# A graph network and a gated expert layer: one expert unit instead of two beside the finishing stage, loop bodies of sixteen groups, a new order in the second edge loop

## The chip, the cores and the metric

The kernel runs on one core of a Trainium2 chip. The metric is the device time of one execution in microseconds. The kernel before takes 12083.16 us, the median of three runs (12081.11 to 12085.84).

## The reference, cut to what matters

There are 12500 nodes of 256 features. A graph attention layer (GATv2, four heads of 64) runs over 200000 edges and a self loop for each node; then each node goes through four expert networks (256 to 512 to 256 with GELU), mixed by gates that a second, small graph attention (four heads of 4 values) computes over 131072 edges.

```python
s = leaky_relu(x_l[src] + x_r[dst] + e_feat)            # first graph
alpha = einsum('ehc,hc->eh', s, att)
ex = exp(alpha - segment_max(alpha, dst)[dst])
h = segment_sum(ex / (segment_sum(ex, dst)[dst] + 1e-16) * x_l[src], dst) + bias
x = x + (layernorm(x) + silu(h))
...
e = leaky_relu(a_src[src] + a_dst[dst])                 # second graph, on z = layernorm(x)
ee = exp(e - segment_max(e, dst)[dst])
agg = segment_sum(ee / (segment_sum(ee, dst)[dst] + 1e-16) * h[src], dst) + b_gat
scores = layernorm(agg).reshape(M, 4, 4).mean(1)        # two best experts of four, softmax
for ei in range(4):
    out = out + g[ei] * (gelu(z @ W1[ei] + b1[ei]) @ W2[ei] + b2[ei])
```

## The kernel before, in words

Nodes lie in 98 blocks of 128, handled as 49 pairs. Edges are sorted by target block into tiles of 128; four tiles make a group (GROUP). The first graph has 439 groups, the second 305. The stages follow each other: sorting of the edges and node projections (0 to 2717 us), the first edge loop (to 7597), the finishing stage over the 49 pairs (to 8675), a short passage in which VectorE builds the gate rows, the second edge loop (8741 to 11748), the gates, and the mixing of the experts' outputs.

Each engine has its own program, and all waits are written by hand as semaphore counts. In an edge loop an engine runs `body(t, ...)` for each group t; the body works on group t and on its neighbours t-1, t+1 and t+2, and within an engine everything goes in the order of the body. The bodies are unrolled: the first UNROLL groups are written out, then a hardware loop (`Fori`) runs with UNROLL bodies in each pass, then the rest is written out (`run_groups` L147 and `run_all` L126 for the first loop, `run_units` L1684 for the second). `Step` (L98) turns a group number into buffer indices. A record buffer `rec` holds the indices of a group; SyncE's `load` fills it ahead (L894, L1708). GpSimd gathers source rows from DRAM (L916, L1730) and, beside the first loop, scatters the second graph's records (`pool_scatter2`, L615): four columns of 32 for each group.

An expert unit is one expert for one pair of node blocks: `unit_hidden` (L1631, first layer, sixteen products at L1638), `unit_gelu` (L1653, ScalarE), `unit_output` (L1643, second layer, products at L1649), `unit_store` (L1663). There are 4 x 49 = 196 units. Experts 0 and 1 (NODE_EXPERTS) run beside the finishing stage, experts 2 and 3 (LOOP_EXPERTS) in the bodies of the second loop at the places SPOTS = (0, 2, 4, 6) of eight.

In the second loop TensorE's body goes: masked scores of tiles 0 and 1 (L1766), first layer of the unit, product of the maxima of group t-1 (`edge_max`, L1777), masked scores 2 and 3, transpositions of the one-hots of t+2 (L1743), second layer, aggregate of t-1 (L1786), sums of t+2 (L1753), transposition of the scores of t+1 (L1760). VectorE's body takes the maxima of the four tiles (`tile_max`, L1942), with the steps of the neighbours between: `shift` (L1886), `weighted` (L1937, the rows times their weights, which the aggregate waits for), `maximum`, `max_low` (L1985, last ahead of `edge_max`), `onehots` (L1881), `add_new`, and `turn` (L1930), the copy of the transposed scores that TensorE's next body starts with. ScalarE's body: store of the unit before, GELU of this unit, `weights` of t-1 (exponent of what `shift` made), copy of the one-hots. In the first loop the copy is L1162 and `shift` is L1110.

In the finishing stage ScalarE's body for pair q is: exponent (L1319), copy of the mean (L1307), GELU of the unit of pair q-1 (L1659), tanh (L1325), store, copies of the transposed node rows (L1332, L1333), GELU of the second unit, copy of the gate scores (L1338), store of the second unit. VectorE's L1463 waits for the exponent, TensorE's L1384 are the transpositions of the new rows and L1355 those of the mean.

## Time and profile before

| | |
|---|---|
| profiled execution | 12083.36 us |
| its span | 12081.7 us |
| granted TensorE clock, mean | 0.84 of 2.4 GHz |
| VectorE busy | 8883.6 us (74%) |
| TensorE busy, products | 8347.7 us (69%) |
| GpSimd busy | 5757.1 us (48%) |
| ScalarE busy | 3988.0 us (33%) |
| packets of queues 14 and 8, "instruction" | 525 (4.30 MB) and 34 (0.56 MB) |

PE is TensorE, PEld its weight loads, DVE VectorE, ACT ScalarE, POOL GpSimd, SP SyncE. A line L12 is line 12 of the kernel. In a timeline a bracket behind a row is the idle time of the engine just before it and what ended it; "issue" is idle time that no wait in the profile explains. TensorE's clock has two levels, 1.0 and 0.5 of 2.4 GHz; a stretch's number is their mean. A float32 product is recorded as two passes, so a layer of a unit shows sixteen.

### The profile page before, as it was taken

How to read it: one execution, taken by the hardware profiler on the slowest of the kernel's cores; microseconds unless marked ns; L12 is line 12 of the kernel's file. 1: busy time of each engine (PE TensorE's matmuls, PEld its weight loads, DVE VectorE, ACT ScalarE, POOL GpSimd, SP SyncE). 2: the span in 40 equal slices, each digit the busy share in tenths (PEclk: the TensorE clock that was granted, in tenths of full speed). 3: DMA queues.
4: the chain of work that ended last, by engine and by line, in shares of the span. 5: the costliest groups of instructions: out<-in, count | busy, mean ns of one | idle time of the engine just before them, and what ended most of it. 6: DMA issues, size and time to landing. Idle time of an engine off the chain costs nothing. (4 is left out here: it accounts for less than half of the span.)

```text
span 12081.7 us, 195117 instructions
## 1 busy us (share of the span) xinstructions
PE 8347.7 (69%) x47889; PEld 6504.4 (54%) x47889; DVE 8883.6 (74%) x27680; ACT 3988.0 (33%) x12972; POOL 5757.1 (48%) x6036
## 2 busy tenths in 40 slices
PE   0000057708999989899898999788777777776654
PEld 0000023306777777777777777677666666665542
DVE  7788777718888888888888888555455555557777
ACT  0000001105555555555555555444333333321100
POOL 0377777775777777776333333000033333334432
PEclk9999976659999999999999999899877777775555
DMA  2011123312222222222222223222311111110026
GB/s 76 5 13 12 13 53 74 76 24 73 76 77 77 78 76 76 78 77 77 76 77 78 76 76 78 73 73 73 64 19 18 18 18 19 18 17 8 8 33 229
DMA packets 952191, 681.62 MB, mean 56 GB/s; under 512 B 554650, under 2 KB 876947, under 8 KB 951120
## 3 DMA queue, kind: packets, MB, share of 16 engines
q0 software_dynamic: 210816, 281.76, 10.9%
q1 hardware_dynamic: 617542, 274.81, 8.8%
q10 hardware_dynamic: 123274, 120.20, 3.0%
q14 instruction: 525, 4.30, 0.1%
q8 instruction: 34, 0.56, 0.0%
HBM read 524.16 MB, written 152.05 MB: 56 GB/s over the span
## 5 line engine op out<-in xcount | busy, mean ns | idle before, releaser
L916 POOL DMA_INDIRECT wide<-xl_table,rec x1756 | 1705.8, 971 | 1763.5 <-PE bank L992 1196.4
L1730 POOL DMA_INDIRECT wide<-gate_table,rec x1220 | 1151.6, 944 | 1906.6 <-PE bank L1786 1243.9
L572 POOL DMA_INDIRECT records<-staged_rec,staged_slot x1563 | 1670.8, 1069 | 504.7 <-issue 462.5
L1065 ACT ACTIVATE wide<-wide,weight 128x65 f32<-128x65 f32 x7024 | 1782.0, 339 | 14.2
L640 POOL DMA_INDIRECT records<-staged_rec,staged_slot x1024 | 1046.0, 1021 | 333.2 <-issue 305.2
L946 PE MATMUL bank<-wide 128*128 128x256 f32 x3512 | 1182.1, 419 | 2.0 <-ACT attrT L1040 0.9
L1167 DVE TENSOR_REDUCE tmax<-bank 128x4 f32<-128x512 f32 x1756 | 1093.8, 682 | 9.5 <-PE bank L972 3.3
L500 PE MATMUL bank<-arena,ones 128*128 128x98 f32 x4 | 1.5, 470 | 1572.7 <-DVE arena L427 1572.7
L948 PE MATMUL bank<-we_store,attrT 76*128 76x256 f32 x3512 | 1070.3, 386 | 0.0
L992 PE MATMUL bank<-wide 128*128 128x277 f32 x3512 | 1057.1, 425 | 2.2 <-ACT wide L1065 2.2
L1766 PE MATMUL bank<-scoreT,select 92*128 92x128 bf16 x4880 | 572.6, 276 | 538.1 <-DVE scoreT L1930 435.2
L1638 PE MATMUL bank<-arena,wide 128*128 (+1 forms) x3136 | 894.1, 448 | 0.0
L500 PEld LDWEIGHTS bank<-arena,ones 128*128 128x128 f32 x4 | 1.0, 310 | 1573.4 <-DVE arena L427 1327.1
L1942 DVE TENSOR_REDUCE tmax<-bank 128x4 f32<-128x512 f32 x1220 | 808.7, 684 | 14.6 <-PE bank L1766 5.9
L1057 ACT ACTIVATE weight<-shifted 128x16 f32<-128x16 f32 x439 | 94.9, 216 | 2159.7 <-DVE shifted L1110 2159.7
L1638 PEld LDWEIGHTS bank<-arena,wide 128*128 128x128 f32 x3136 | 716.0, 233 | 126.2
L948 PEld LDWEIGHTS bank<-we_store,attrT 76*128 76x128 f32 x3512 | 685.9, 195 | 99.9
L1766 PEld LDWEIGHTS bank<-scoreT,select 92*128 92x128 bf16 x4880 | 384.7, 122 | 656.7 <-issue 451.9
L992 PEld LDWEIGHTS bank<-wide 128*128 128x128 f32 x3512 | 660.4, 199 | 116.2 <-issue 3.0
L972 PE MATMUL bank<-scoreT,select 92*128 92x128 bf16 x7024 | 639.4, 226 | 105.0 <-DVE tmax L1167 100.6
L465 DVE TENSOR_TENSOR_SCAN arena<-arena 128x320 f32<-128x320 f32 (+4 forms) x784 | 656.5, 879 | 50.3 <-DVE arena L461 0.2
L946 PEld LDWEIGHTS bank<-wide 128*128 128x128 f32 x3512 | 591.3, 197 | 183.7 <-ACT attrT L1040 69.3
(305 smaller groups left out, 18322.0 us busy)
## 6 DMA issues: line engine op xcount, KB each, us to landing
wide<-xr_table SPq DMA_DIRECT2D x878, 128.0 KB
y_table<-wide ACTq DMA_DIRECT2D x196, 256.0 KB
arena<-y_table SPq DMA_DIRECT2D x49, 1024.0 KB, 8.3
records<-staged_rec,staged_slot POOLq DMA_INDIRECT x2587
wide<-xl_table,rec POOLq DMA_INDIRECT x1756
wide<-gate_table,rec POOLq DMA_INDIRECT x1220, 2.4
records<-wide SPq DMA_DIRECT2D x4, 4170.5 KB, 25.9
rec<-records SPq DMA_DIRECT2D x439, 38.0 KB, 2.8
```

The source lines that it names most:

```text
L572: nc.gpsimd.indirect_dma_start(out=out_rows, out_offset=bass.IndirectOffsetOnAxis(ap=staged_slot[0:r, o, j:j + 1], axis=0), in_=staged_rec ...
L640: nc.gpsimd.indirect_dma_start(out=out_rows, out_offset=bass.IndirectOffsetOnAxis(ap=staged_slot[:, 0, j:j + 1], axis=0), in_=staged_rec2[ ...
L916: nc.gpsimd.indirect_dma_start(out=tab[:, o, j * g.row:j * g.row + g.width], out_offset=None, in_=xl_table, in_offset=bass.IndirectOffsetO ...
L946: nc.tensor.matmul(dst, ohT[:, o, j, :], trow[:, t.half, p * FEAT:(p + 1) * FEAT], start=True, stop=False)
L948: last = nc.tensor.matmul(dst, attrT[:, o, :], we_sb[:, j, :], start=False, stop=p not in ROWS_ON_PE)
L992: last = nc.tensor.matmul(AGG[p][:, 0:g.acc], oh[:, o, j, :], tab[:, o, j * g.row + HEADS:(j + 1) * g.row], start=(j % 2 == 0), stop=(j % ...
L1065: last = nc.scalar.activation(row, row, ACT.Copy, scale=weight[:, j * HEADS + h:j * HEADS + h + 1])
L1167: nc.vector.tensor_reduce(tmax[:, j, :], MASKED[j % 2][:, :].rearrange("p (h e) -> p h e", h=HEADS), AX.X, ALU.max).then_inc(s.m_read, 1)
L1638: last = nc.tensor.matmul(into[half][:, (c % 2) * 2 * P:(c % 2 + 1) * 2 * P].rearrange("p (t n) -> p t n", t=2), w[:, r, c * P:(c + 1) * P ...
L1730: nc.gpsimd.indirect_dma_start(out=tab2[:, o, j * g.width:(j + 1) * g.width], out_offset=None, in_=gate_table, in_offset=bass.IndirectOffs ...
L1766: last = nc.tensor.matmul(MASKED[j % 2][:, h * P:(h + 1) * P], select[:, j * HEADS + h, :], scoreT[:, t.half, :], start=True, stop=True)
L1942: nc.vector.tensor_reduce(tmax[:, j, :], MASKED[j % 2][:, :].rearrange("p (h e) -> p h e", h=HEADS), AX.X, ALU.max).then_inc(s.m_read, 1)
```

## The change

One expert (0) instead of two runs beside the finishing stage, three run in the second loop, at nine places of sixteen groups. UNROLL goes from 8 to 16 for both edge loops; the record buffers stay eight (RECS), and the scatter beside the first loop does two chunks in each pass. In the second loop TensorE multiplies out the maxima of group t in its own body, behind the sums and ahead of the scores' transposition; the aggregate of t-1 goes ahead of the unit's second layer, and the transpositions go ahead of masks 2 and 3. VectorE does `shift` and the one-hots (now of t+2 instead of t+3) at the head of its body and `weighted` ahead of the third tile maximum. ScalarE's body is not changed.

```diff
--- before.py
+++ after.py
@@ -39,10 +39,11 @@
 ROWS = SPLIT + GROUP * BITS
 MARK = float(2 ** 23)
 OUTSIDE = float(2 ** 23 + 2 ** 14)
-NODE_EXPERTS, LOOP_EXPERTS = (0, 1), (2, 3)
+NODE_EXPERTS, LOOP_EXPERTS = (0,), (1, 2, 3)
 ROWS_ON_PE = (1,)
 SLOTS = 4
-UNROLL = 8
+UNROLL = 16
+RECS = 8
 SLOPE = 0.2
 EPS = 1.0e-5
 
@@ -106,8 +107,8 @@
         self.uses = k * (UNROLL // SLOTS) + o // SLOTS
         self.half = o % 2
         self.half_uses = k * (UNROLL // 2) + o // 2
-        self.rec = o % UNROLL
-        self.rec_uses = k + o // UNROLL
+        self.rec = o % RECS
+        self.rec_uses = k * (UNROLL // RECS) + o // RECS
 
     def near(self, d):
         return Step(self.k, self.o + d)
@@ -259,7 +260,7 @@
         staged_attr = sb("staged_attr", [P, 2, G1.chunk * EDGE_DIM])
 
 
-        rec = sb("rec", [P, UNROLL, GROUP * G1.words], I32)
+        rec = sb("rec", [P, RECS, GROUP * G1.words], I32)
 
         WIDE = 9616
         wide = sb("wide", [P, WIDE])
@@ -610,16 +611,19 @@
                 load(k, 1, ch)
             load(TURNS, 0, g.cols - 2 * TURNS * ch)
 
-        SCATTER2_RUNS = G2.cols // G2.chunk
+        CHUNKS = 2
+        SCATTER2_RUNS = G2.cols // (CHUNKS * G2.chunk)
 
         def pool_scatter2(pool, k, o):
 
 
             g = G2
             ch, w = g.chunk, g.words
+            steps = UNROLL // CHUNKS
+            turn, o = k * CHUNKS - (CHUNKS - 1) + o // steps, o % steps
             if o == 0:
-                c = (k - 1) * ch
-                wait(pool, scattered2, (k - 1) * (16 * ch))
+                c = (turn - 1) * ch
+                wait(pool, scattered2, (turn - 1) * (16 * ch))
                 settle(pool, s_settled)
                 rv = staged_rec2.rearrange("p (c w) -> p c w", w=w)
 
@@ -629,14 +633,14 @@
                 nc.gpsimd.tensor_copy(rv[:, :, 0:1], as3(held_src[:, bass.ds(c, ch)]))
                 nc.gpsimd.tensor_copy(rv[:, :, 1:2].bitcast(F32),
                                       as3(held_within[:, bass.ds(c, ch)])).then_inc(staged2, 1)
-                wait(pool, staged2, k * 2 - 1)
+                wait(pool, staged2, turn * 2 - 1)
                 settle(pool, s_settled)
                 nc.gpsimd.tensor_scalar(rv[:, :, 1:2].bitcast(F32), rv[:, :, 1:2].bitcast(F32),
                                         -float(P - 1), MARK + P * (P - 1), ALU.mult, ALU.add).then_inc(staged2, 1)
-                wait(pool, staged2, k * 2)
+                wait(pool, staged2, turn * 2)
                 settle(pool, s_settled)
             out_rows = records[g].rearrange("p (t w) -> (p t) w", w=w)
-            for j in range(o * ch // UNROLL, (o + 1) * ch // UNROLL):
+            for j in range(o * ch // steps, (o + 1) * ch // steps):
                 nc.gpsimd.indirect_dma_start(
                     out=out_rows, out_offset=bass.IndirectOffsetOnAxis(ap=staged_slot[:, 0, j:j + 1], axis=0),
                     in_=staged_rec2[:, j * w:(j + 1) * w], in_offset=None).then_inc(scattered2, 16)
@@ -853,7 +857,7 @@
             def __init__(self, g):
                 def s(name):
                     return sem(f"{name}_{g.name}")
-                self.rec = [s(f"records_{o}") for o in range(UNROLL)]
+                self.rec = [s(f"records_{o}") for o in range(RECS)]
                 self.trow = [s(f"target_rows_{o}") for o in range(2)]
                 self.tab = [s(f"gathered_{o}") for o in range(SLOTS)]
                 self.onehot, self.ohT_psum, self.ohT = s("onehot"), s("onehotT_in_psum"), s("onehotT_ready")
@@ -893,7 +897,7 @@
 
             def load(t):
 
-                wait(sp, s.agg_psum, (t.g - (UNROLL - 1)) * PAIR)
+                wait(sp, s.agg_psum, (t.g - (RECS - 1)) * PAIR)
                 sp.dma_start(rec[:, t.rec, 0:GROUP * g.words],
                              records[g][:, bass.ds(t.g * (GROUP * g.words), GROUP * g.words)]
                              ).then_inc(s.rec[t.rec], 16)
@@ -1626,7 +1630,8 @@
         hid_psum, hid_ready = sem("hidden_in_psum"), sem("hidden_ready")
         y_psum, y_read, y_stored = sem("expert_in_psum"), sem("expert_read"), sem("expert_stored")
         UNITS, NODE_UNITS = EXPERTS * PAIRS, len(NODE_EXPERTS) * PAIRS
-        SPOTS = {1: (0, 4), 2: (0, 2, 4, 6), 3: (0, 1, 2, 4, 5, 6), 4: tuple(range(UNROLL))}[len(LOOP_EXPERTS)]
+        SPOTS = (0, 2, 4, 5, 7, 9, 11, 13, 14)
+        PER_RUN = len(SPOTS)
 
         def unit_hidden(pe, u, q, w, into):
 
@@ -1676,15 +1681,15 @@
             if not some or o not in SPOTS or (isinstance(k, int) and k < 0):
                 return None
             i, n = SPOTS.index(o), len(LOOP_EXPERTS)
-            u = k * (2 * n) + (NODE_UNITS + i)
+            u = k * PER_RUN + (NODE_UNITS + i)
             if isinstance(u, int) and u >= UNITS:
                 return None
-            return u, k * 2 + i // n, i % n
+            return u, k * (PER_RUN // n) + i // n, i % n
 
         def run_units(engine, groups, body):
 
 
-            full = (UNITS - NODE_UNITS) // (2 * len(LOOP_EXPERTS))
+            full = (UNITS - NODE_UNITS) // PER_RUN
             for g in range(UNROLL):
                 body(step_of(g), groups - 1 - g, True)
             with engine.Fori(1, full) as k:
@@ -1707,7 +1712,7 @@
 
             def load(t):
 
-                wait(sp, s.agg_psum, t.g - (UNROLL - 1))
+                wait(sp, s.agg_psum, t.g - (RECS - 1))
                 sp.dma_start(rec[:, t.rec, 0:GROUP * g.words],
                              records[g][:, bass.ds(t.g * (GROUP * g.words), GROUP * g.words)]
                              ).then_inc(s.rec[t.rec], 16)
@@ -1795,18 +1800,17 @@
                 masked(t, 1)
                 if unit:
                     unit_hidden(pe, unit[0], unit[1], w1_sb[:, unit[2], :, :], HID)
-                if not start:
-                    edge_max(t.near(-1))
+                if left >= 2:
+                    transposes(t.near(2))
                 masked(t, 2)
                 masked(t, 3)
-                if left >= 2:
-                    transposes(t.near(2))
+                if not start:
+                    aggregate(t.near(-1))
                 if unit:
                     unit_output(pe, unit[0], w2_sb[LOOP_EXPERTS[unit[2]]], Y)
-                if not start:
-                    aggregate(t.near(-1))
                 if left >= 2:
                     sums(t.near(2))
+                edge_max(t)
                 if left >= 1:
                     score_transpose(t.near(1))
             for g0 in (0, 1):
@@ -1817,7 +1821,6 @@
             wait(pe, hid_ready, 2 * NODE_UNITS)
             wait(pe, y_read, NODE_UNITS)
             run_units(pe, g.groups, body)
-            edge_max(step_of(g.groups - 1))
             aggregate(step_of(g.groups - 1))
 
         NODE_WEIGHTS = 16 * (2 * len(NODE_EXPERTS) + 1)
@@ -1997,13 +2000,17 @@
                     r8 = register_blocks(mybir.EngineType.DVE, g, (t.g - 1) * GROUP, 2 * GROUP)
                     before_regs, regs = list(r8)[:GROUP], list(r8)[GROUP:]
                 u, b = t.near(1), t.near(-1)
+                if not start:
+                    shift(b)
+                if left >= 2:
+                    onehots(t.near(2))
                 if left >= 1:
                     bits(u)
                 tile_max(t, (0, 1))
-                if not start:
-                    shift(b)
                 if left >= 1:
                     add_targets(u)
+                if not start:
+                    weighted(b)
                 tile_max(t, (2,))
                 if left >= 1:
                     add_sources(u)
@@ -2019,8 +2026,6 @@
                 wait(v, s.me_psum, t.g - (SLOTS - 1))
                 wait(v, s.rescale, t.g - (SLOTS - 1))
                 maximum(t, regs, 0)
-                if not start:
-                    weighted(b)
                 if left >= 1:
                     low(u)
                 n.wait()
@@ -2031,8 +2036,6 @@
                 falls_and_high(t)
                 n.wait()
                 max_low(t)
-                if left >= 3:
-                    onehots(t.near(3))
                 if not start:
                     add_new(b, before_regs, 0)
                     n.wait()
@@ -2041,7 +2044,7 @@
                     add_new(b, before_regs, 1)
                 if left >= 1:
                     turn(u)
-            for g0 in range(3):
+            for g0 in range(2):
                 onehots(step_of(g0))
             first = step_of(0)
             bits(first)
```

## Rows read from the trace of the kernel before

**Rows 1.** Stretches: length, busy us by engine (x instructions), granted clock, DMA

```profile
2717.00:7597.00 4880.00, 4398.86 (x26332) 3484.04 (x26332) 4272.08 (x12729) 2666.18 (x10082) 2763.73 (x2896) 0.96 0.30 76
...
8741.00:10796.00 2055.00, 1623.65 (x10979) 1378.17 (x10980) 1151.24 (x5578) 627.97 (x1254) 729.32 (x774) 0.74 0.11 18
```

**Rows 2.** Copies L1162 from 2910 us, then from 3115: count, ns, first, last

```profile
L1162 DVE COPY scoreT<-bank x417: 211/213/222, 2910.9 to 7526.9; 92x128 bf16<-92x128 bf16 x139
...
L1162 DVE COPY scoreT<-bank x7: 211/213/215, 3115.8 to 3178.4; 92x128 bf16<-92x128 bf16 x7
```

**Rows 3.** Timeline at a return of the first loop: start, us, work [idle before]

```profile
3093.48 0.17 DVE L1110 TENSOR_TENSOR shifted<-score,bank 128x16 f32<-128x16 f32 x1 [3.59 <-issue]
...
3093.80 1.09 PE L931 MATMUL bank<-ident,wide 128*128 128x128 f32 x4 [3.00 <-DVE shifted L1110]
```

**Rows 4.** DMA queues, 2730 to 2912 us, then 2912 to 7500: packets, MB, share

```profile
q8 instruction: 9, 0.15, 0.4%
...
q14 instruction: 309, 2.53, 0.2%
```

**Rows 5.** Variance L1484 in the finishing stage, 7700 to 8669 us: first and last

```profile
L1484 DVE TENSOR_SCALAR variance<-mv x45: 168/169/171, 7717.1 to 8668.1; 128x2 f32<-128x2 f32 x45
```

**Rows 6.** Timeline of one pair in the finishing stage

```profile
8113.38 0.19 ACT L1338 COPY arena<-bank 128x32 f32 x1
...
8120.02 0.70 DVE L1463 TENSOR_TENSOR arena<-arena,small 128x520 f32 x1 [7.11 <-ACT small L1319]
...
8120.40 0.38 PE L1355 MATMUL bank<-ident,small 128*18 128x128 f32 x2
...
8124.10 0.63 ACT L1325 ACTIVATE wide<-wide 128x512 f32<-128x512 f32 x1
...
8129.70 0.65 PE L1384 MATMUL bank<-ident,wide 128*128 128x128 f32 x4 [0.18 <-DVE wide L1487]
```

**Rows 7.** Two stretches of that pair, as in rows 1

```profile
8120.40:8124.80 4.40, 2.54 (x14) 1.99 (x13) 3.42 (x8) 3.84 (x7) 0.00 (x0) 1.00 0.00 0
...
8124.80:8128.20 3.40, 3.40 (x10) 2.70 (x9) 2.95 (x8) 0.00 (x0) 0.09 (x1) 0.51 0.11 14
```

**Rows 8.** Copies L1930, all, then 9251 to 10787.5 us: first and last

```profile
L1930 DVE COPY scoreT<-bank x305: 211/214/221, 8740.6 to 11739.6; 92x128 bf16<-92x128 bf16 x153
...
L1930 DVE COPY scoreT<-bank x145: 212/214/214, 9251.1 to 10787.1; 92x128 bf16<-92x128 bf16 x145
```

**Rows 9.** Timeline of a second-loop body with an expert unit

```profile
9271.94 0.21 DVE L1930 COPY scoreT<-bank 92x128 bf16<-92x128 bf16 x1
...
9273.11 6.38 PE L1638 MATMUL bank<-arena,wide 128*128 x16
...
9280.43 3.72 PE L1649 MATMUL bank<-wide,staged_rec 128*128 128x256 f32 x16
...
9281.68 0.22 ACT L1851 ACTIVATE weight<-shifted 128x16 f32<-128x16 f32 x1
...
9283.98 0.96 PE L1786 MATMUL bank<-wide 128*128 128x20 f32 x8
...
9286.28 0.21 DVE L1930 COPY scoreT<-bank 92x128 bf16<-92x128 bf16 x1
```

**Rows 10.** Timeline of a second-loop body without a unit

```profile
11098.78 0.21 DVE L1930 COPY scoreT<-bank 92x128 bf16<-92x128 bf16 x1
...
11099.95 0.40 PE L1777 MATMUL bank<-max_split,wide 128*128 128x4 bf16 x8
...
11104.35 0.17 DVE L1985 TENSOR_TENSOR max_split<-new_max,max_split 128x8 bf16<-128x8 f32 x1
...
11105.54 0.32 PE L1760 MATMUL bank<-ident_b,score_split 128*92 128x128 bf16 x1
...
11105.70 0.69 DVE L1881 TENSOR_TENSOR wide<-iota_v,rec 128x512 f32<-128x512 f32 x1 [1.19 <-PE bank L1786]
...
11106.92 0.21 DVE L1930 COPY scoreT<-bank 92x128 bf16<-92x128 bf16 x1
```

## Prediction

> **What bounds the kernel now.** I read the stretches of the span first. The first edge loop takes 4880 of the 12082 us; VectorE is busy for 4272 of them and TensorE for 4399, at a granted clock of 0.96 (near 2.4 GHz). The second edge loop, while it carries expert units, runs at a mean clock of 0.74, that is, partly at 1.2 GHz [rows 1].
>
> First loop: 417 score copies (L1162) give 4616 us over 416 groups, 11.10 us each, but inside a body of eight they stand 10.45 us apart [rows 2]. So each return to the head of the body costs 8 x (11.10 - 10.45) = 5.2 us. The timeline shows why: behind the last copy VectorE does nothing for 3.59 us that any wait explains, and TensorE, which has fed itself its first products, then stands for 3.00 us [rows 3]. The instruction queues tell the source: queue 14 moves 309 packets of 8 KB in the loop, some six for each pass, while queue 8 moves 9 packets (0.15 MB) during the unrolled groups and the first pass and none after it [rows 4]. I read queue 14 as VectorE's code, fetched anew at each return, and queue 8 as TensorE's, which for a body of eight groups stays resident.
>
> Finishing stage: 45 pairs of node blocks stand 21.6 us apart [rows 5]. In one pair VectorE waits 7.11 us for ScalarE's exponent (L1319), which stands in ScalarE's order behind the store of the second expert unit; the copy of the gate scores (L1338), after which it could run with one unit only, is at 8113.38, the exponent reaches VectorE at 8120.02 [rows 6].
>
> Second loop: 305 score copies (L1930) over 2999 us; with units 144 groups take 1536 us, 21.3 us for a group with a unit plus a plain one [rows 8]. A unit body is TensorE's: from copy to copy 14.34 us, of which the first layer (L1638) takes 6.38 us because it runs at 1.2 GHz to near its end, the second (L1649) 3.72 us at 2.4 GHz [rows 9]. A plain body is a chain through VectorE: 8.14 us from copy to copy, with 1.19 us of wait for the aggregate ahead of the one-hots (L1881), and one-hots and the additions between the maxima and the copy [rows 10].
>
> **The change part by part.** Against the profiled execution's own 12083.4 us (span 12081.7, 1.7 around it, 0.2 above the median).
>
> 1. Bodies of sixteen, first loop. The loop has 53 passes of 8, so 52 returns; with 16 it has 26 passes, 25 returns. If a return costs the same, 27 x 5.2 = 140 us less. Against it: TensorE's body grows from some 9 x 16 KB for 17 groups of code, 8.5 KB a group and 68 KB a body [rows 4], to 136 KB, and no row shows whether that stays resident. Bound: nothing more, or a further stall as long as VectorE's 3.59 us behind it. I take 0.7 us for each of 25, since TensorE stands idle in that place anyway [rows 3]: -122 us, between -140 and -45. ScalarE's body doubles too; it waits there for VectorE's shift, as long as the stall lasts. SyncE's and GpSimd's orders stay (records eight ahead, the same scatter of 32 columns per eight groups).
>
> The Trainium skill (Runtime: NRT & Kernel Launch, Instruction fetch mechanics) gives TensorE a 128 KiB instruction memory and the other engines 32 KiB, filled strictly in sequence, and says that a taken branch outside what is resident stalls. Here VectorE refetches in rows 4 as it says; by it TensorE's 136 KB would not stay resident and both loops would pay at TensorE's returns.
>
> 2. One unit in the finishing stage. ScalarE loses a GELU and a store, TensorE 32 products. The exponent then follows L1338: table load 1.28 and 0.2 us, nearly no wait, -7 us of VectorE's. What is late next is ScalarE's tanh (L1325): it stands behind the remaining unit's GELU. From the end of the first layer to tanh's end 4.3 us (8120.40 to 8124.73), then 5.0 to the transpositions (8129.70) [rows 6], then 3.2 for transpositions, copies and gate product, then the first layer, 3.5 us at 2.4 GHz: 16.0 us a pair, -5.6. But TensorE now has gaps in every pair. The stretch in which it was busy 2.54 of 4.40 us was followed by a clock of 0.51 [rows 7]; a first layer at 1.2 GHz costs up to 3.3 us more. I take 3.0 more: 19.0 us, -2.6 x 48 = -125 us; bounds -270 (all at 2.4 GHz) and -40. Behind the last pair VectorE's 25 us of gate rows hide the last units either way. The weights of one more expert (1 MB) before the second loop: 0 to 5 us, I take 3.
>
> 3. Second loop, plain body. New head: register load 0.67 us after the copy, shift, one-hots 0.6, bits, first maximum at 1.6 us instead of 1.0: +0.6. Middle: shift gone from it, -0.1. Tail: before, from L1985 to the copy 2.57 us (11104.35 to 11106.92); now L1777 (0.40) and L1760 (0.32) follow at once on TensorE and the copy comes 0.85 us after L1985's start, the additions beside it: -1.7 [rows 10]. 8.14 - 1.2 = 6.9 us. Nobody waits for the aggregate: `weighted` is ahead of the third maximum and TensorE aggregates beside the rest.
>
> 4. Second loop, unit body. The order now is first layer, transpositions, masks 2 and 3, aggregate, second layer. The aggregate waits for `weighted`, that for ScalarE's exponent, and ScalarE's order is unchanged: GELU of this unit, table load, exponent. The exponent ends at 9281.90, 2.4 us after the first layer [rows 9]. Before, the second layer ran meanwhile (from 9280.43). Now it stands behind: weighted until 9282.2, aggregate 0.8, second layer 3.5, sums, L1777 and L1760 0.6: next copy at 9287.1 instead of 9286.28, +0.8 us. And TensorE, with transpositions and two masks done in 0.9 us behind the first layer's last issue, stands idle some 2.0 us in the middle (9280.2 to 9282.2). A gap like that (1.9 us idle in 4.4) came before the fall in rows 7, so I expect the clock to fall in most unit bodies and the second layer and aggregate to run at 1.2 GHz in part: bounds 0 and 3.3 us (the stretch that VectorE and TensorE need at both levels), taken 1.6. The old unit body was 13.4 us on average (21.3 less 7.9); new after a plain body 13.6 + 0.8 + 1.6 = 16.0 us; two of nine units now follow another and may find the clock up in the first layer, -2.4: 13.6 us.
>
> 5. Number of groups. 147 units, nine in sixteen groups: 7 x 16.0 + 2 x 13.6 + 7 x 6.9 = 187.5 us a body; 16 bodies 3000 us. Then 49 groups, 3 with units: 48 + 46 x 6.9 + 3.6 for one return = 369. TensorE's returns: in unit loops VectorE's stall lay beneath the first layer and cost nothing; TensorE's body is now near 2 x 63 KB, and a stall of its own stands in the open: 0 to 3.7 us x 14, I take it, +52. Sum 3421 against 3001: +420 us.
>
> Total: 12083.4 - 122 - 125 + 3 + 420 = 12259, **12260 us**, slower by 1.5%.
>
> **The rivals.** (a) The clock stays up across the 2.0 us gap. For it: the first loop's TensorE waits often for short times and has 0.96; a gap split over busy work may not count. Against it: rows 7. Then units are 14.4 and 12.0 us, a body 173.1, the second loop 3185, +184: 12083.4 - 247 + 3 + 184 = 12023 us. (b) The same, and TensorE's longer bodies cost nothing, and the finishing stage gains 4.2 us a pair: -140 - 200 + 3 + 132 = 11880 us. For it: nothing shows a TensorE refetch yet, and its gaps in the finishing stage are short. Against it: both gaps and code size are on the wrong side of what the rows show. (c) The low clock holds through aggregate and second layer in full, 3.3 us instead of 1.6: +250, 12510 us; for it: the aggregate's twenty columns are little work, so the clock may not come back at once. The sign turns at a loop body of 176 us, that is, where the unit bodies average 14.2 us: below it the change gains. (d) The change doesn't do what it says: plain bodies stay at 8.1 us because the one-hots at the head push the first maximum and TensorE's later steps; with (a)'s clock this gives 12023 + 158 x 1.2 = 12213, inside my range.
>
> **How the numbers follow.** Forecast (with d) 0.54, (a) 0.20, (b) 0.12, (c) 0.12, else 0.02. The forecast's own range is 12130 to 12400. 12080 plus or minus 24 us (0.2%, about what a measurement of this kernel can tell from no change) is reached by the upper part of (a), some 0.06, and 0.02 of the forecast. Faster: most of (a) and (b), 0.29. Slower 0.63, same 0.08. The range leaves the lower half of (b) and the upper part of (c) out: 11900 to 12480.
>
> **What would show it.** Step 1: 25 idle stretches of 3.6 us ahead of L1110, and packets in queue 8 within the loop if TensorE refetches; copies L1162 10.8 us apart on average. Step 2: no wait over 1 us ahead of L1463, pairs 19 us apart, a lower clock in the stage than before. Step 3: plain copies L1930 6.9 us apart, no wait ahead of L1881. Step 4: L1786 waits for L1937 in unit bodies, TensorE idle 2 us before it, the clock falling just then, 16 us from copy to copy. I am wrong if the clock row stays at 1.00 over the second layer, or if ScalarE's exponent comes earlier than its order in the code lets it.

## The result, and the profile after

The changed kernel takes 12283.1 us, the median of four runs (12225.3 to 12297.8), against 12082.1 us before: ratio 1.016, interval 1.013 to 1.019, so it is 1.6% slower, clear of the noise. The forecast was 12260 us. The profiled execution is the shortest of the changed kernel's, 12225.25 us, 58 us under the median; the part on the finishing stage says where those 58 us are likely to lie.

From the page of the kernel after: span, clock row (tenths, 40 slices), instruction queue of TensorE.

```profile
span 12223.6 us, 193174 instructions
...
PEclk9555566659999999999999998866888888888755
...
q8 instruction: 472, 7.73, 0.3%
```

In sum TensorE and VectorE are busy as long as before (8358 and 8898 us for 8348 and 8884), so nearly all of the 142 us is idle time on both. Such a sum hides that TensorE's second layers became longer and other stretches shorter. Queue 8, TensorE's code, moves 472 packets instead of 34.

The three copies that mark the stages, before (first loop; the second's is in [rows 8]), then after, first and second loop: count, ns, first and last start.

```profile
L1162 DVE COPY scoreT<-bank x439: 211/213/222, 2740.6 to 7589.3; 92x128 bf16<-92x128 bf16 x147
```

```profile
L1166 DVE COPY scoreT<-bank x439: 208/213/222, 2734.8 to 7496.5; 92x128 bf16<-92x128 bf16 x147
...
L1933 DVE COPY scoreT<-bank x305: 214/221/222, 8527.9 to 11879.1; 92x128 bf16<-92x128 bf16 x153
```

Differences of these starts, and of the spans' ends, give the stages, in us:

| stage | before | after | difference | forecast |
|---|---|---|---|---|
| up to the first copy of loop 1 | 2740.6 | 2734.8 | -5.8 | 0 |
| first loop | 4848.7 | 4761.7 | -87.0 | -122 |
| finishing stage, up to the first copy of loop 2 | 1151.3 | 1031.4 | -119.9 | -122 |
| second loop | 2999.0 | 3351.2 | +352.2 | +420 |
| behind it | 342.1 | 344.5 | +2.4 | 0 |
| span | 12081.7 | 12223.6 | +141.9 | +176 |

**First loop.** Copies from the 33rd to the 417th group (24 bodies of sixteen), nine of one body (eight steps), and queue 8 between 2912 and 7500 us (to set beside [rows 2] and [rows 4]).

```profile
L1166 DVE COPY scoreT<-bank x385: 208/213/222, 3074.0 to 7259.5; 92x128 bf16<-92x128 bf16 x193
...
L1166 DVE COPY scoreT<-bank x9: 211/212/214, 3110.8 to 3193.9; 92x128 bf16<-92x128 bf16 x9
...
q8 instruction: 286, 4.69, 0.4%
```

A body takes 4185.5 / 24 = 174.4 us. A group inside one body is 83.1 / 8 = 10.39 us long, but over all passes the fifteen steps that cross no return are 10.49 us on average, so a group is no shorter than the 10.45 of before. At 10.45 us a group, a return costs 174.4 - 16 x 10.45 = 7.2 us (5.2 before). Queue 8 moves 286 packets in the 26 passes; before, none. The waits between 3074 and 7260 us (total, times, longest), and the timeline of one return, beside [rows 3]:

```profile
PE bank L976 <- issue: 122.5, 43, 4.1
...
PE bank L950 <- DMA wide<-xl_table,rec: 18.4, 15, 1.9
```

```profile
3419.02 0.22 DVE L1166 COPY scoreT<-bank 92x128 bf16<-92x128 bf16 x1
...
3422.62 0.34 PE L976 MATMUL bank<-scoreT,select 92*128 92x128 bf16 x3 [2.92 <-issue]
3422.81 0.17 DVE L1114 TENSOR_TENSOR shifted<-score,bank 128x16 f32<-128x16 f32 x1 [3.58 <-issue]
...
3425.93 0.69 PE L976 MATMUL bank<-scoreT,select 92*128 92x128 bf16 x5 [2.97 <-issue]
```

VectorE's own stall is still 3.58 us. TensorE stands twice at its first masks, 2.92 and 2.97 us, the second time behind the end of VectorE's stall: 122.5 / 24 = 5.1 us in each of the 24 passes, where one stop of 3.00 us stood before: 2.1 us more, and the return costs 2.0 more. Fifteen times TensorE also waits for a gather of source rows, 18.4 / 24 = 0.8 us a pass; eight of these waits stand in the last group ahead of the return, seven in or near the middle of the body.

**Finishing stage.** Variance L1488 in two stretches (count, first and last start), then the second stretch with all engines, and the first with the second layer (L1654) alone: length, busy us by engine, granted clock, DMA (as [rows 5] and [rows 7]).

```profile
L1488 DVE TENSOR_SCALAR variance<-mv x15: 168/169/170, 7605.9 to 7845.4; 128x2 f32<-128x2 f32 x15
...
L1488 DVE TENSOR_SCALAR variance<-mv x25: 168/169/170, 7946.8 to 8438.4; 128x2 f32<-128x2 f32 x25
...
7950.00:8441.90 491.90, 399.67 (x1299) 319.98 (x1297) 289.51 (x721) 170.13 (x313) 16.52 (x24) 0.67 0.21 63
...
7620.00:7857.00 237.00, 53.20 (x223) 42.10 (x221) 0.88 0.25 78
```

The stage has two patterns with the same instructions. In the first, pairs are 239.5 / 14 = 17.1 us apart at a mean clock of 0.88; in the second, 491.6 / 24 = 20.5 us at 0.67. The timeline of a pair of each kind shows the lever: the second layer takes 3.72 us in one and 6.56 in the other, where the transpositions (L1388) come when it ends. TensorE's idle time ahead of it is 1.41 us in both.

```profile
7704.96 3.72 PE L1654 MATMUL bank<-staged_attr,staged_rec 128*128 128x256 f32 x16 [1.41 <-ACT staged_rec L1664]
...
8107.09 6.56 PE L1654 MATMUL bank<-staged_attr,staged_rec 128*128 128x256 f32 x16 [1.41 <-ACT staged_rec L1664]
...
8113.49 0.60 PE L1388 MATMUL bank<-ident,wide 128*128 128x128 f32 x4
...
8119.87 0.70 DVE L1467 TENSOR_TENSOR arena<-arena,small 128x520 f32 x1 [2.30 <-ACT small L1323]
```

Four more kernels below share this stage's code, and in their profiled executions nearly all pairs are of the long kind: the stage takes 1091 to 1093 us in each, 60 us more than here. The 58 us between the profiled execution and the median are of that size. That the other runs of the changed kernel had only long pairs is argued from this, not seen; the clock of two of the other three fits it (a mean of 0.795 for the 0.801 here).

**Second loop.** All copies of sixteen bodies with their units, then those of the 49 groups behind them.

```profile
L1933 DVE COPY scoreT<-bank x257: 220/221/222, 8527.9 to 11517.7; 92x128 bf16<-92x128 bf16 x129
...
L1933 DVE COPY scoreT<-bank x49: 214/221/222, 11517.7 to 11879.1; 92x128 bf16<-92x128 bf16 x49
```

A body takes 2989.8 / 16 = 186.9 us, the rest 361.4. Timeline: a plain body, then a body with a unit (beside [rows 9] and [rows 10]).

```profile
9289.41 0.22 DVE L1933 COPY scoreT<-bank 92x128 bf16<-92x128 bf16 x1 [1.35 <-PE bank L1765]
...
9296.48 0.22 DVE L1933 COPY scoreT<-bank 92x128 bf16<-92x128 bf16 x1
...
9297.66 5.18 PE L1643 MATMUL bank<-arena,wide 128*128 x16
...
9305.03 0.22 ACT L1854 ACTIVATE weight<-shifted 128x16 f32<-128x16 f32 x1
...
9305.28 0.24 DVE L1940 TENSOR_TENSOR wide<-wide,weight 128x80 f32<-128x80 f32 x1 [5.81 <-ACT weight L1854]
...
9305.58 1.07 PE L1791 MATMUL bank<-wide 128*128 128x20 f32 x8 [1.85 <-DVE wide L1940]
...
9306.49 5.39 PE L1654 MATMUL bank<-we_store,staged_rec 128*128 128x256 f32 x16
...
9312.29 0.22 DVE L1933 COPY scoreT<-bank 92x128 bf16<-92x128 bf16 x1 [2.79 <-PE bank L1765]
```

The plain body takes 7.07 us, the unit body 15.81. Over the fifteen passes of the loop, plain bodies average 6.95 us, a unit body behind a plain one 15.24 and one behind another unit 14.55. Here it is TensorE that waits, for VectorE's weighted rows, which wait for ScalarE's exponent behind GELU and table load. The waits between 8896 and 11500 us (total, times, longest), and the first and second layer alone from 9000 to 11400 us (busy us and records on TensorE and its loads, clock, DMA):

```profile
DVE wide L1940 <- ACT weight L1854: 698.1, 125, 6.6
...
PE bank L1791 <- DVE wide L1940: 231.9, 125, 1.9
...
9000.00:11400.00 2400.00, 590.03 (x1856) 464.69 (x1856) 0.81 0.11 19
9000.00:11400.00 2400.00, 544.59 (x1840) 425.07 (x1840) 0.81 0.11 19
```

Each of 125 units costs TensorE 1.86 us of standing still, and the second layer takes 544.59 / 1840 x 16 = 4.74 us on average, against 3.72 in [rows 9]; the first takes 5.09. The average mixes two cases. Of the 115 second layers in this stretch 49 took 3.7 us and 66 took 5.0 to 6.7, though the wait ahead of the aggregate was 1.85 us in all of them. Where the second layer was short the first had been slow (5.8 us on average), and where it was long the first had been shorter (4.6).

### The profile page after: what moved, and what is told of

It reads as the page before. It is cut to its first block and busy times, and to the rows that moved or that the text cites. A ratio compares the mean times of both kernels' runs of the same rounds, so it can differ in the third digit from the quotient of the medians.

```text
span 12223.6 us, 193174 instructions
## 1 busy us (share of the span) xinstructions
PE 8358.2 (68%) x47889; PEld 6478.5 (53%) x47889; DVE 8898.0 (73%) x27680; ACT 4101.7 (34%) x13070; POOL 5775.5 (47%) x6036
## 5 line engine op out<-in xcount | busy, mean ns | idle before, releaser
L1643 PE MATMUL bank<-arena,wide 128*128 (+1 forms) x3136 | 1044.3, 505 | 0.0
L996 PE MATMUL bank<-wide 128*128 128x277 f32 x3512 | 1024.2, 415 | 2.1 <-ACT wide L1069 2.1
L1643 PEld LDWEIGHTS bank<-arena,wide 128*128 128x128 f32 x3136 | 817.2, 268 | 164.3
L976 PE MATMUL bank<-scoreT,select 92*128 92x128 bf16 x7024 | 638.6, 226 | 227.3 <-issue 129.8
L976 PEld LDWEIGHTS bank<-scoreT,select 92*128 92x128 bf16 x7024 | 449.0, 100 | 482.8 <-DVE tmax L1171 274.5
L996 PEld LDWEIGHTS bank<-wide 128*128 128x128 f32 x3512 | 645.2, 194 | 110.5 <-issue 3.0
L950 PEld LDWEIGHTS bank<-wide 128*128 128x128 f32 x3512 | 573.9, 192 | 200.4 <-issue 101.8
L1940 DVE TENSOR_TENSOR wide<-wide,weight 128x80 f32<-128x80 f32 x305 | 71.9, 236 | 817.5 <-ACT weight L1854 817.5
```

The lines of the kernel that those rows point to most:

```text
L950: nc.tensor.matmul(dst, ohT[:, o, j, :], trow[:, t.half, p * FEAT:(p + 1) * FEAT], start=True, stop=False)
L976: last = nc.tensor.matmul(MASKED[j % 2][:, h * P:(h + 1) * P], select[:, j * HEADS + h, :], scoreT[:, t.half, :], start=True, stop=True)
L996: last = nc.tensor.matmul(AGG[p][:, 0:g.acc], oh[:, o, j, :], tab[:, o, j * g.row + HEADS:(j + 1) * g.row], start=(j % 2 == 0), stop=(j % ...
L1643: last = nc.tensor.matmul(into[half][:, (c % 2) * 2 * P:(c % 2 + 1) * 2 * P].rearrange("p (t n) -> p t n", t=2), w[:, r, c * P:(c + 1) * P ...
```

## The experiments

All were timed beside the kernel before (12082 to 12086 us in their runs). The lengths of stages are taken as above, from the first and last copies in the profiled execution.

**1. Bodies of sixteen alone.** The kernel before, with this and the scatter and buffers that go with it:

```diff
-UNROLL = 8
+UNROLL = 16
+RECS = 8
...
+        SPOTS = (0, 2, 4, 6, 8, 10, 12, 14)
```

> The kernel before with nothing but the bodies of sixteen groups (experts two and two, old order, units at every second place). Theory: the first loop gains what it gained in the changed kernel, 87 us (25 returns of 7.2 us for 52 of 5.2 us, the longer return being TensorE's code, fetched anew); in the second loop the unit stretch pays 2.1 us at each of 11 returns (+23) and the plain stretch gains 7 returns of 2.8 us (-20): together -85 us, 11995 us, and some 450 packets in queue 8. Rival, TensorE's longer code costs nothing where VectorE's stall stands anyway: -130 us, 11950 us. Rival, the longer bodies cost more in the second loop than they bring in the first: 12080 us or more.

Measured 12006.9 us (11992.7 to 12018.6), ratio 0.994 (0.992 to 0.996): 77 us less. The first loop is 74 us shorter (4775.0 for 4848.7), the second 8 us (2990.7), and queue 8 moves 423 packets. The first theory's size fits; TensorE's longer code is not free, and the longer bodies are not what made the changed kernel slower.

**2. The changed kernel with the old order in the second loop** (TensorE's and VectorE's bodies as before; one and three experts):

```diff
                 if unit:
                     unit_hidden(pe, unit[0], unit[1], w1_sb[:, unit[2], :, :], HID)
+                if not start:
+                    edge_max(t.near(-1))
+                masked(t, 2)
+                masked(t, 3)
                 if left >= 2:
                     transposes(t.near(2))
-                masked(t, 2)
-                masked(t, 3)
-                if not start:
-                    aggregate(t.near(-1))
                 if unit:
                     unit_output(pe, unit[0], w2_sb[LOOP_EXPERTS[unit[2]]], Y)
+                if not start:
+                    aggregate(t.near(-1))
...
-                edge_max(t)
...
```

> The changed kernel with the old order of the second loop's bodies on TensorE and VectorE (bodies of sixteen and experts one and three stay). Theory, the new order makes unit bodies longer (15.2 us on average for 13.4) and plain ones shorter (6.9 to 7.0 us for 7.9 and, without units near, 8.15): a loop body with nine units is 9 x 13.4 + 7 x 7.95 + 2.1 = 178 us instead of 187.7, 16 of them -150 us, the 49 groups behind them +50 us: 100 us below the changed kernel. Rival, the order gains in both kinds of bodies and the third expert alone makes the loop longer: 150 to 200 us above the changed kernel. Rival, unit bodies are bound by the two layers at whatever clock: plain bodies alone lose, 158 x 1.0 = +160 us.

Measured 12111.7 us (ten runs, 12067.2 to 12151.1), ratio 1.0025 (1.001 to 1.004): 171 us below the changed kernel. The second loop takes 3185.8 us instead of 3351.2, a body 174.1 us. So the first theory holds, and the order costs more than it foresaw. With run 1 this splits the whole change, each link from median to median: bodies of sixteen -77, one and three experts +105, the new order +171, together some +200. The last two links both end in this kernel and carry the spread of its runs, some 40 us either way.

**3. The aggregate behind the second layer again**, all else as changed:

```diff
-                if not start:
-                    aggregate(t.near(-1))
                 if unit:
                     unit_output(pe, unit[0], w2_sb[LOOP_EXPERTS[unit[2]]], Y)
+                if not start:
+                    aggregate(t.near(-1))
```

> The changed kernel with the aggregate of group t-1 put back behind the unit's second layer on TensorE; nothing else is changed. Theory, the aggregate's wait for ScalarE's exponent is what makes unit bodies long: the second layer can start when the GELU is done, 2.8 us earlier (9303.7 instead of 9306.5 us in one body of the changed kernel), the aggregate adds 0.8 to 1.1 us behind it: 1.8 us less in each of 147 units, 265 us below the changed kernel's profiled 12225 us, 11960 us. Rival, the clock of the layers sets the length (both layers together 10.6 us at the mixed clock) and a place where TensorE doesn't stand still lowers it elsewhere: within 60 us of the changed kernel. Rival, the aggregate's result then comes too late for VectorE's additions ahead of the copy, as before the change: 0 to 100 us slower than the changed kernel.

Measured 11968.9 us (11931.5 to 11983.7), ratio 0.990 (0.988 to 0.991): 314 us below the changed kernel, the second loop 3022.3 us. Moving this one step back turns the loss into a gain over the kernel before. The theory holds, but not in full: the loop gains 329 us, 2.2 us a unit, where it named 1.8 us of waiting, and it left out the layer's clock. The second layer alone between 9000 and 11400 us:

```profile
9000.00:11400.00 2400.00, 470.54 (x2025) 373.81 (x2023) 0.77 0.12 21
```

The second layer is back at 470.54 / 2025 x 16 = 3.72 us; 1.0 us of the 2.2 is this layer. The mean clock of the stretch is lower than in the changed kernel (0.77 for 0.81), and yet the loop is shorter: the mean doesn't order the two kernels, since it counts TensorE's idle stretches too.

**4. The exponents ahead of the GELU on ScalarE**, all else as changed:

```diff
+                if not start:
+                    weights(t.near(-1))
                 if unit:
                     unit_gelu(act, unit[0], LOOP_EXPERTS[unit[2]], HID)
-                if not start:
-                    weights(t.near(-1))
```

> The changed kernel with ScalarE's order in the second loop turned round: the exponents of group t-1 ahead of the unit's GELU. Theory, the wait of 1.85 us ahead of the aggregate goes, because the exponent follows the shift at the head of the body, and the aggregate then fills the time in which the second layer waits for the GELU: 2.0 to 2.5 us less in each of 147 units, 300 to 370 us below the changed kernel, 11860 to 11925 us. Rival, the table load moves to the head of the body behind the unit and the one for GELU comes later, so that the second layer starts as late as now: no change, or up to 100 us slower. Rival, the wait goes but the clock takes it back: half of the gain, 12050 us.

Measured 11859.6 us (11858.4 to 11876.3), ratio 0.982 (0.980 to 0.984): 423 us below the changed kernel. The expected time (11860 to 11925) is met at its lower end, but partly by luck. The second loop is 455 us shorter (2895.9), 3.1 us a unit and not 2.0 to 2.5; the expectation started from the profiled 12225 us, and against that execution the finishing stage is 61 us longer here (1092.8) and the first loop 24 us (4786.0), which takes the surplus back. Timeline of a unit body:

```profile
9026.10 0.22 ACT L1854 ACTIVATE weight<-shifted 128x16 f32<-128x16 f32 x1 [4.88 <-DVE shifted L1889]
...
9028.06 0.23 DVE L1940 TENSOR_TENSOR wide<-wide,weight 128x80 f32<-128x80 f32 x1
...
9033.24 1.02 PE L1791 MATMUL bank<-wide 128*128 128x20 f32 x8
...
9034.11 3.70 PE L1654 MATMUL bank<-wide,staged_rec 128*128 128x256 f32 x16
```

The weighted rows are there five us before TensorE asks for them, the aggregate runs without a wait in the time that the GELU needs, and the second layer follows at 3.70 us. The new order was not wrong; one instruction on an engine it left alone stood too late.

**5. Experts two and two again, on top of run 4:**

```diff
-NODE_EXPERTS, LOOP_EXPERTS = (0,), (1, 2, 3)
+NODE_EXPERTS, LOOP_EXPERTS = (0, 1), (2, 3)
...
-        SPOTS = (0, 2, 4, 5, 7, 9, 11, 13, 14)
+        SPOTS = (0, 2, 4, 6, 8, 10, 12, 14)
```

> The changed kernel with the exponents of group t-1 ahead of the GELU on ScalarE (as in the run before) and, besides, experts two and two again (units at every second place of sixteen). Theory, an expert more in the loop costs more than it saves in the finishing stage: 98 units of 12.6 us, 207 plain bodies of 6.95 us and 2.2 us at each of 12 returns are 2704 us for 2896 with three experts, the finishing stage takes 60 us more (1152 for 1093): 130 us below the 11860 us of the kernel with three, 11730 us. Rival, units that stand apart find the clock low and last longer: as much as 1 us each, 11830 us. Rival, the split of the experts is worth nothing: 11860 us.

Measured 11726.9 us (11718.6 to 11734.0), ratio 0.970 (0.969 to 0.972), 133 us below run 4: the second loop 163 us shorter (2732.5), the finishing stage 58 us longer (1150.9). A third expert in the loop costs more than it saves.

**6. Bodies of twelve, on top of run 5:**

```diff
-UNROLL = 16
-RECS = 8
+UNROLL = 12
+RECS = 6
...
-        CHUNKS = 2
+        CHUNKS = 1
...
-        SPOTS = (0, 2, 4, 6, 8, 10, 12, 14)
+        SPOTS = (0, 2, 4, 6, 8, 10)
```

> The same kernel (exponent first, experts two and two) with bodies of twelve groups instead of sixteen; the record buffers are six so that they divide the body. Theory, TensorE's code for twelve groups (102 KB by 8.5 KB a group) stays resident, that for sixteen (136 KB) is fetched anew: no packet in queue 8 within the first loop after its first pass, a return there costs 5.2 us as with eight groups (35 of them 182 us) instead of 7.2 us (25 of them 180 us): the first loop is as long as with sixteen within 10 us; in the second loop the 2.2 us at the head of each body with units go, -25 us. Rival, the longer return is VectorE's own and not a fetch of TensorE's: 35 x 7.2 us, 70 us more than with sixteen in the first loop. Rival, even twelve groups don't stay: packets in queue 8 and the same 70 us.

Measured 11749.7 us (11744.6 to 11754.2), 23 us above run 5. Copies of 33 bodies of the first loop, and the queues in that stretch:

```profile
L1166 DVE COPY scoreT<-bank x397: 206/213/221, 2996.7 to 7348.4; 92x128 bf16<-92x128 bf16 x199
...
q8 instruction: 298, 4.88, 0.5%
```

A body takes 4351.7 / 33 = 131.9 us, a return 131.9 - 12 x 10.45 = 6.5 us (7.2 at sixteen), and queue 8 moves nine packets of 16 KB in each pass. The last rival holds in its cause: twelve groups don't stay resident either, and I had TensorE's code too small. Its size was too large: the first loop is 40 us longer than in run 5 (4796.6 for 4756.8), not 70. In the second loop, between 8650 and 10600 us, queue 8 has no packet at twelve groups and 117 at sixteen, and the loop is 18 us shorter (2714.4): there the first theory holds. The six record buffers differ from the other kernel too; whether they cost anything, no run tells apart.

**7. A filler in the gap.** The changed kernel, where TensorE transposes the one-hots four times in a body with a unit:

```diff
-            def transposes(t):
+            def transposes(t, times=1):
...
-                for j in range(GROUP):
+                for j in list(range(GROUP)) * times:
...
-                    transposes(t.near(2))
+                    transposes(t.near(2), 4 if unit else 1)
```

> The changed kernel, and in each body with a unit TensorE transposes the one-hots of group t+2 four times instead of once (twelve products more, 1.8 us at 2.4 GHz, with the same result), so that it works through the time in which it stood still ahead of the aggregate. Theory, the idle stretch of 1.85 us makes the clock fall and the second layer takes 5.4 instead of 3.7 us: with the stretch filled the clock stays up, 1.0 to 1.6 us less in each of 147 units, 150 to 230 us less than the changed kernel. Rival, the stretch has nothing to do with the clock: the filler runs partly at 1.2 GHz and pushes the second layer back, 0 to 150 us more. Rival, the idle time moves to another place in the body and the clock falls there: within 60 us of the changed kernel.

Measured 12097.5 us (ten runs, 12049.4 to 12121.3): 186 us below the changed kernel, with twelve products more in each unit body. One body, the second layer alone in the loop, and the wait ahead of the aggregate between 8896 and 11500 us:

```profile
9308.60 1.91 PE L1748 MATMUL bank<-ident,wide 128*128 128x128 f32 x16
...
9312.49 3.70 PE L1654 MATMUL bank<-wlr_sb,staged_rec 128*128 128x256 f32 x16
...
9000.00:11400.00 2400.00, 455.08 (x1968) 364.53 (x1968) 0.84 0.11 20
...
PE bank L1791 <- DVE wide L1940: 72.9, 132, 0.9
```

The second layer takes 455.08 / 1968 x 16 = 3.70 us, and all 123 in this stretch are that short: with the gap down to 72.9 / 132 = 0.55 us the clock under the second layer stays at its upper level. The first layer still runs partly at the lower one (4.96 us). A kernel that does more work and waits for the same exponent is faster; this is the run that shows that the gap lowers the clock under the second layer, in 66 of the 115 units counted above, and not the order of the instructions as such. Closing it so is worth 186 us.

**8. The second layer last in the finishing stage**, all else as changed:

```diff
-                if some:
-                    output(q - 1, 0)
                 wait(pe, z_ready, q + 1)
...
                 last.then_inc(zg_psum, 1)
+                if some:
+                    output(q - 1, 0)
...
+                if not (isinstance(q, int) and q < 2):
+                    store(q - 2, 0)
                 if some:
                     gelu(q - 1, 0)
```

> The changed kernel, and in the finishing stage TensorE does the second layer of the unit last in its body, behind the gate product, and ScalarE stores that unit one pair later, ahead of the next GELU. Theory, pairs are 20.5 us long where the second layer runs at 1.2 GHz (6.56 us, the transpositions wait for it) and 17.1 us where it runs at 2.4 GHz (3.72 us); behind the gate product it stands beside VectorE's chain, so that all pairs take 17 us or less: from the last copy of the first loop to the first of the second about 950 us instead of 1093 (1031 in the execution with both kinds of pairs), 80 to 140 us below the changed kernel. Rival, the low clock then lengthens the first layer and the mean's products instead, which VectorE waits for: 1093 us and no gain. Rival, the exponent waits for the store that now stands ahead of the GELU: 20 us a pair or more.

Measured 12442.9 us (12431.6 to 12457.0), 160 us above the changed kernel; the stage takes 1249.5 us, pairs 23.9. The last rival has the size (20 us a pair or more), but its reason, the exponent's wait, is 1.2 us here; what is late is the tanh:

```profile
8104.24 0.43 DVE L1480 TENSOR_SCALAR wide<-wide 128x512 f32<-128x512 f32 x1 [8.65 <-ACT wide L1331]
...
8113.18 6.33 PE L1656 MATMUL bank<-staged_attr,staged_rec 128*128 128x256 f32 x16
...
8119.35 3.62 PE L1645 MATMUL bank<-arena,wide 128*128 x16
```

Both layers and the next mean now stand in one row on TensorE; ScalarE's tanh stands behind the mean's copy, the store that was moved ahead and the GELU, and VectorE waits 8.65 us for it. How much of this is the second layer's new place and how much the store's, no run tells apart. Once more a step was moved on one engine and what it then delayed stood on another, as in the change itself.

**9. A filler in the finishing stage**, all else as changed:

```diff
                 wait(pe, mean_attr_T, q + 1)
-                for t in range(2):
+                for t in range(2) if isinstance(q, int) and q == 0 else (0, 1) * 3:
```

> The changed kernel, and in the finishing stage TensorE does the products of the mean three times instead of once (eight products more with the same result, 1.9 us at 2.4 GHz), most of it in the 1.41 us in which it stood still ahead of the second layer. Theory, the pairs of 20.5 us are those in which the clock has fallen by the second layer (6.56 us for 3.72 us): with the gap filled most pairs fall into the other pattern, 17.1 to 17.6 us, so that the stage takes 970 to 1010 us in each execution instead of 1093 (or 1031), 80 us less than the changed kernel's median of 12283 us. Rival, the clock falls for another reason than this gap: pairs of 20.5 to 22.4 us, 0 to 90 us more. Rival, the filler lengthens the chain by as much as it saves: the median as before, 12283 us.

Measured 12189.8 us (12185.9 to 12234.0), 93 us below the changed kernel; the stage takes 984.5 us. The second layer alone, between 7950 and 8400 us, in this kernel and then in the changed one:

```profile
7950.00:8400.00 450.00, 134.23 (x416) 104.07 (x416) 0.88 0.24 73
```

```profile
7950.00:8400.00 450.00, 143.92 (x352) 109.25 (x352) 0.67 0.21 64
```

It takes 5.16 us instead of 6.54 at a clock of 0.88 instead of 0.67, and most pairs are 17.1 or 18.8 us apart; TensorE's wait of 1.41 us ahead of it is gone. So it is the clock that makes the long pairs long. The stage is 108 us shorter than the 1092 us of stages with long pairs, and 47 us shorter than in the profiled execution of the changed kernel. The second loop, whose code is the same, took 30 us more in this execution (3380.8); the difference lies at the heads of its bodies (20.8 us for 18.1), and I can't explain it.

**10. The exponent ahead of the second unit's store in the finishing stage, on top of run 5:**

```diff
+                if not (isinstance(q, int) and q < 2):
+                    store(q - 2, 1)
                 if rows == P:
                     mean(q + 1)
...
-                if some and len(NODE_EXPERTS) > 1:
-                    store(q - 1, 1)
```

> The fastest kernel so far (exponents first in the second loop, experts two and two, bodies of sixteen, 11727 us), and in the finishing stage ScalarE stores the second unit of a pair behind the next pair's exponent instead of ahead of it. Theory, VectorE's wait of 7.11 us for the exponent goes, since the exponent follows the copy of the gate scores (8113.4 us) by 1.5 us and not by 6.6; with two units TensorE then sets the pair, 18.4 us busy of 21.6: 19.0 to 20.0 us a pair, 80 to 125 us less, 11600 to 11650 us. Rival, TensorE has gaps in the pair then and its clock falls: no gain, 11727 us. Rival, as in the run with the second layer last, the chain over mean, GELU and tanh becomes longer: 50 us or more slower.

Measured 11712.2 us (11708.5 to 11715.6), ratio 0.969 (0.968 to 0.971), 15 us below run 5 instead of 80 to 125. The exponent's wait did shrink; what is late next:

```profile
8107.47 0.70 DVE L1468 TENSOR_TENSOR arena<-arena,small 128x520 f32 x1 [1.93 <-ACT small L1323]
...
8116.85 0.43 DVE L1479 TENSOR_SCALAR wide<-wide 128x512 f32<-128x512 f32 x1 [5.33 <-ACT wide L1331]
...
7620.00:8500.00 880.00, 781.52 (x3545) 652.02 (x3543) 494.91 (x1231) 384.11 (x741) 28.24 (x41) 0.92 0.24 74
```

7.11 us of wait became 1.93, and 5.33 us came up ahead of L1479, for the tanh behind a GELU that follows TensorE's first layer; TensorE is busy for 781.5 of 880 us (770.1 in run 5), so with two units an order on another engine has little left to gain; that TensorE bounds the stage is argued from this share. This is the fastest version, 3.1% below the kernel before.

## Why the prediction came close, and where its steps missed

**Step 1, first loop: right in mechanism, too small in size.** The 25 stalls ahead of L1114 are there (3.66 us on average), and TensorE refetches, as feared. But I took 0.7 us for the latter, and a return costs 7.2 us, not 5.9: the refetch doesn't fit beneath VectorE's stall, since TensorE's second stop comes behind it. 25 returns x 1.3 us are 33 of the 35 us that the term fell short: -87 instead of -122, inside its bounds. The size of the code was wrong too: 8.5 KB a group came from nine packets counted from 2730 us on. By the passes it is 298 / 33 x 16 KB / 12 = 12 KB for a group at twelve, and 286 / 26 x 16 / 16 = 11 KB at sixteen. By this estimate what I called 68 KB for eight groups is 90 to 100. In the second loop of run 5 queue 8 moves 96 packets in ten passes (8959 to 10470 us): 9.6 KB a group, so that twelve groups are some 115 KB. The Trainium skill (Runtime: NRT & Kernel Launch, Instruction fetch mechanics) gives TensorE an instruction memory of 128 KiB, as cited in the prediction. The runs agree: eight groups of the first loop and twelve of the second (some 115 KB) move no packet and so stay; twelve of the first (some 145 KB) and sixteen of either don't.

**Step 2, finishing stage: the sum fits one execution, by an average over two things.** I forecast 19.0 us a pair: 16.0 and 3.0 for a lower clock. Real pairs are 17.1 or 20.5 us; the profiled execution has both, and its mean makes -120 look right against -122. In executions with only long pairs the term is about -60. That the mean fits is luck. The term of the clock was mis-sized: 1.1 us in one pattern, 4.5 in the other, against bounds of 0 and 3.3. I let only the first layer run slow. In the long pairs it does (6.41 us on average, 5.48 in the short), but the second layer runs slow too (6.54 us), and the transpositions wait for it. Also wrong: "no wait over 1 us ahead of L1463" (now L1467): 2.30 us in the long pairs, none over 1 us in the short.

**Step 3, plain body: right.** Forecast 6.9 us, 6.95 on average; the 49 groups behind the sixteen bodies take 361.4 us, forecast 369.

**Step 4, unit body: the mechanism as forecast, the price of the clock too high.** L1791 waits for L1940, 1.86 us on average (forecast 2.0), and the clock falls; run 3, run 4 and run 7 show it from three sides. The second layer costs 1.0 us more through the clock (4.74 for 3.72) and the first 0.4 less than its old average of 5.5 us (433.5 us of L1638 in 1270 records, between 9000 and 10700 us), not 1.6 more in all. Behind a plain body a unit body takes 15.24 us on average, forecast 16.0; the 15.81 of the body shown is one of the longer ones. Behind another unit it takes 14.55, forecast 13.6, so the clock found up there was worth less than the 2.4 us I took.

**Step 5, the sum over the groups: +420 forecast, +352 measured.** 187.5 us a body without TensorE's returns was forecast, 186.9 with them measured. A return at the head of a unit body costs 2.8 us on average (18.1 us over fourteen returns, for 15.24 without one; the one below takes 17.73, from 9271.68 to 9289.41), not 3.7. TensorE's stall and VectorE's lie beside each other here:

```profile
9271.68 0.22 DVE L1933 COPY scoreT<-bank 92x128 bf16<-92x128 bf16 x1
...
9274.82 1.03 PE L1771 MATMUL bank<-scoreT,select 92*128 92x128 bf16 x8 [3.18 <-issue]
...
9275.48 0.17 DVE L1889 TENSOR_TENSOR shifted<-score,bank 128x16 f32<-128x16 f32 x1 [3.58 <-issue]
```

So of the 3.7 x 14 = 52 us that I added on top 40 were there. The greater part of the 68 us too many, some 50, are the unit bodies, and 8 the groups behind them.

**The total** of 12260 us, 23 below the median, is thus closer than its terms, and that is luck: the first loop fell 35 us short of its gain and the second was 68 us better than feared, while the median most likely carries a finishing stage some 60 us longer than forecast. Of the rivals, (a) had named the right lever: with the gap closed the second layer stays at 3.70 us (runs 4 and 7), though neither run takes its 12023 us. (b) fell with the 472 packets: the longer bodies cost something. (c), the low clock in full, fell in the second loop, where 8 of 115 second layers took 6.6 us or more; something like it holds in the finishing stage's long pairs. (d) fell with plain bodies of 6.95 us.

## What to carry to other kernels

When a step is moved ahead of another on one engine, look up what it waits for on all engines: the aggregate, moved ahead by one place, now needed an exponent that stood behind a GELU in an order nobody had touched, and mending that order was worth 423 us where the change had lost 201. Price a gap on TensorE twice, as the idle time and as the layer behind it at 1.2 GHz (which happened here behind 66 of 115 gaps of 1.85 us); where the gap can't be closed, products that repeat a result in it can pay. And measure the code of a loop body by the packets of a pass that refetches it, for each engine, before making the body longer.

## What the runs showed that I had not expected

- The finishing stage ran in two stable patterns with the same code, 17.1 and 20.5 us a pair, fifteen short steps in a row and then 28 long ones, within one execution.
- Work added to an engine shortened the kernel twice: 1.9 us of repeated products in each unit body made the kernel 186 us shorter (run 7), and 1.9 us in each pair of the finishing stage 93 us (run 9).
- In the first loop a TensorE body fetched anew stalls the engine twice at each return, 2.92 and 2.97 us with a few products between.
- A lower mean clock went with a shorter loop (run 3: 0.77 and 3022 us; changed kernel: 0.81 and 3351 us).
- The same gap did not always bring the clock down: 1.85 us stood ahead of all second layers of the changed kernel, and 49 of 115 ran at full speed behind it; the 1.41 us of the finishing stage stood in pairs of both patterns.
- Open: what decides between the two patterns of the finishing stage, and between the two lengths of the second layer; why the kernels of runs 2 and 7 spread over 84 and 72 us; and why some gathers of source rows are late in the bodies of sixteen.
